# Attention with a mixture of experts on one core: nine probability slots, one more group of lead, and the tanh three groups later

## The edit

The probability slots become nine, numbered over the whole stream; the ninth is a tile of its own, for whose room the gate tile goes (the gate is written into the product tile) and the two product tiles share one of their parts. At the start of a unit 27 score groups and 12 values have been issued instead of 30 and 14, so that scores lead values by three groups instead of two. The tanh stands at the same place of the stream, which is three groups later within its unit. In units where a sweep ends inside one of the two long runs of three values, the runs are cut as 2, 1, 3 or 4, 0, 2. VectorE takes a sweep's output that ends there ahead of the second gate instead of after the hidden tile.

```diff
-NPB = 8
+NPB = 9
-FIRST_VALUES = 14
-FIRST_GROUPS = 2 * FIRST_VALUES + 2
+FIRST_VALUES = 12
+FIRST_GROUPS = 2 * FIRST_VALUES + 3
-TANH_AT = 41
+TANH_AT = 44
+def part_at(u, j):
+    return j if u % 2 else (j + 1) % 3
+def long_gaps(u):
+    stop = -(FIRST_VALUES + u * UNIT_VALUES) % NT
+    return (2, 1, 3) if stop == 2 else (4, 0, 2) if stop == 4 else (3, 0, 3)
...
-        probs = sb("probs", [P, NPB, 2 * QC], f32)
+        probs = sb("probs", [P, NPB - 1, 2 * QC], f32)
-        gate_in = sb("gate_in", [P, CH], f32)
-        prod = [sb(f"prod{b}", [P, 3, CH], f32) for b in range(2)]
+        prod = sb("prod", [P, 5, CH], f32)
+        probs_8 = sb("probs_8", [P, 2 * QC], f32)
+        def prob_at(n):
+            return probs[:, prob_slot(n), :] if prob_slot(n) < NPB - 1 else probs_8[:, :]
+        def prod_of(u):
+            return prod[:, 0:3, :] if u % 2 else prod[:, 2:5, :]
...
             def unit(u):
+                first, late, second = long_gaps(u)
                 next_scores(3)
                 up_both(u, 0)
                 next_scores(3)
-                next_values(3)
+                next_values(first)
                 next_scores(3)
                 up_both(u, 1)
+                next_values(late)
                 next_scores(3)
-                next_values(3)
+                next_values(second)
                 next_scores(3)
...
             value_rows(INNER + 1)
-            next_scores(1)
+            next_scores(2)
...
             for u in range(UNITS):
                 unit(u)
-            next_scores(1)
             for n in range(6):
...
 (VectorE, in each unit)
                 join(u, 2)
+                take_values(m + 4)
                 move_scores(u, 8)
                 if real:
                     gate(u, 1)
                     product(u, 1)
                 if u:
                     hidden(u - 1)
-                take_values(m + 4)
-                if u:
                     hidden_hi(u - 1)
                     hidden_lo(u - 1)
```

More of the change, by code:

```diff
@@ L163, in score_buffer, with prob_slot @@
     return (turn * GH + g) % SB
-def prob_slot(g):
-    return g % NPB
+def prob_slot(n):
+    return n % NPB
 def layer_program(nc, x, wqT, wkT, wvT, gT, gate_b, w1, w3, w2, b13, b2, ident, hones, prefix, ones, steps_c, out):
@@ L215, in layer_program @@
         pos = sb("pos", [P, NT, TOP], u32)
-        tile_f = sb("tile_f", [1, ST], f32)
-        tile_r = sb("tile_r", [1, ST], f32)
         tile_slot = sb("tile_slot", [1, ST], i32)
@@ L221, in layer_program @@
         krow = sb("krow", [1, P + H], f32)
+        tile_f, tile_r = krow[0:1, 0:ST], krow[0:1, ST:2 * ST]
         qbound = sb("qbound", [P, 2], f32)
@@ L911, in values @@
                 for j in range(QCH):
-                    slot = prob_slot(sweep * GS + 2 * kt + j // 2)
+                    slot = prob_at(h * GH + sweep * GS + 2 * kt + j // 2)
                     last = pe.matmul(bank(O_BANK)[VW * j:VW * (j + 1), :], v_head[:, kt, :],
-                                     probs[:, slot, (j % 2) * QC:(j % 2 + 1) * QC], start=(kt == 0), stop=(kt == NT - 1))
+                                     slot[:, (j % 2) * QC:(j % 2 + 1) * QC], start=(kt == 0), stop=(kt == NT - 1))
                 if kt == NT - 1:
@@ L1182, in tanh @@
                     act.wait_ge(s_hlo, u)
-                nc.scalar.activation(hid[:, :, 0:width(u)], prod[u % 2][:, :, 0:width(u)], ACT.Tanh).then_inc(s_tanh, 1)
+                nc.scalar.activation(hid[:, :, 0:width(u)], prod_of(u)[:, :, 0:width(u)], ACT.Tanh).then_inc(s_tanh, 1)
             for h in range(H):
@@ L1197, in _ @@
                         act.wait_ge(s_moved, moved_up_to(h * GH + g))
-                        nc.scalar.activation(probs[:, prob_slot(g), :], probs[:, prob_slot(g), :], ACT.Exp,
+                        nc.scalar.activation(prob_at(h * GH + g), prob_at(h * GH + g), ACT.Exp,
                                              scale=ENERGY_SCALE).then_inc(s_exp, 1)
@@ L1201, in _ @@
                         act.wait_ge(s_scores, h * GH + (g + 2))
-                        pair = probs[:, prob_slot(g):prob_slot(g) + 2, :].rearrange("p a n -> p (a n)")
+                        pair = probs[:, prob_slot(h * GH + g):prob_slot(h * GH + g) + 2, :].rearrange("p a n -> p (a n)")
                         nc.scalar.activation(pair, bank(2 * score_buffer(h, g), 4), ACT.Exp, scale=ENERGY_SCALE).then_inc(s_exp, 2)
@@ L1205, in _ @@
                         act.wait_ge(s_scores, h * GH + (g + 1))
-                        nc.scalar.activation(probs[:, prob_slot(g), :], bank(2 * score_buffer(h, g), 2), ACT.Exp,
+                        nc.scalar.activation(prob_at(h * GH + g), bank(2 * score_buffer(h, g), 2), ACT.Exp,
                                              scale=ENERGY_SCALE).then_inc(s_exp, 1)
@@ L1668, in gate @@
                 dve.wait_ge(s_ab, 3 * u + j + 1)
-                V.tensor_scalar(gate_in[0:FT[j], 0:width(u)], f_half(0)[0:FT[j], 0:width(u)], bias_sb[0:FT[j], u % 2, j:j + 1], 0.5,
+                V.tensor_scalar(prod_of(u)[0:FT[j], part_at(u, j), 0:width(u)], f_half(0)[0:FT[j], 0:width(u)], bias_sb[0:FT[j], u % 2, j:j + 1], 0.5,
                                 ALU.add, ALU.mult).then_inc(s_gin, 1)
@@ L1673, in product @@
                 dve.wait_ge(s_gin, 3 * u + j + 1)
-                V.scalar_tensor_tensor(prod[u % 2][0:FT[j], j, 0:width(u)], f_half(1)[0:FT[j], 0:width(u)], bias_sb[0:FT[j], u % 2, 3 + j:4 + j],
-                                       gate_in[0:FT[j], 0:width(u)], ALU.add, ALU.mult).then_inc(s_prod, 1)
+                part = prod_of(u)[0:FT[j], part_at(u, j), 0:width(u)]
+                V.scalar_tensor_tensor(part, f_half(1)[0:FT[j], 0:width(u)], bias_sb[0:FT[j], u % 2, 3 + j:4 + j],
+                                       part, ALU.add, ALU.mult).then_inc(s_prod, 1)
             def hidden(u):
                 dve.wait_ge(s_tanh, u + 1)
-                V.scalar_tensor_tensor(hid[:, :, 0:width(u)], hid[:, :, 0:width(u)], 1.0, prod[u % 2][:, :, 0:width(u)], ALU.add, ALU.mult).then_inc(s_hid, 1)
+                V.scalar_tensor_tensor(hid[:, :, 0:width(u)], hid[:, :, 0:width(u)], 1.0, prod_of(u)[:, :, 0:width(u)], ALU.add, ALU.mult).then_inc(s_hid, 1)
             def hidden_hi(u):
                 dve.wait_ge(s_hid, u + 1)
-                own = slice(0, width(u))
-                V.tensor_copy(hid_hi[:, 0:2, own], hid[:, 0:2, own])
-                V.tensor_copy(hid_hi[0:FT[2], 2, own], hid[0:FT[2], 2, own]).then_inc(s_hhi, 1)
+                own, first, last = slice(0, width(u)), part_at(u, 0), part_at(u, 2)
+                V.tensor_copy(hid_hi[:, 0:2, own], hid[:, first:first + 2, own])
+                V.tensor_copy(hid_hi[0:FT[2], 2, own], hid[0:FT[2], last, own]).then_inc(s_hhi, 1)
             def hidden_lo(u):
                 dve.wait_ge(s_hhi, u + 1)
-                own = slice(0, width(u))
-                V.tensor_tensor(hid_lo[:, 0:2, own], hid[:, 0:2, own], hid_hi[:, 0:2, own].bitcast(f32), ALU.subtract)
-                V.tensor_tensor(hid_lo[0:FT[2], 2, own], hid[0:FT[2], 2, own], hid_hi[0:FT[2], 2, own].bitcast(f32),
+                own, first, last = slice(0, width(u)), part_at(u, 0), part_at(u, 2)
+                V.tensor_tensor(hid_lo[:, 0:2, own], hid[:, first:first + 2, own], hid_hi[:, 0:2, own].bitcast(f32), ALU.subtract)
+                V.tensor_tensor(hid_lo[0:FT[2], 2, own], hid[0:FT[2], last, own], hid_hi[0:FT[2], 2, own].bitcast(f32),
                                 ALU.subtract).then_inc(s_hlo, 1)
@@ L1783, in move_scores @@
                 dve.wait_ge(s_scores, n + 1)
-                V.tensor_copy(probs[:, prob_slot(g), :], bank(2 * score_buffer(h, g), 2)).then_inc(s_moved, 1)
-            for half in range(2):
-                V.memset(prod[half][FT[2]:P, 2, :], 0.0)
+                V.tensor_copy(prob_at(h * GH + g), bank(2 * score_buffer(h, g), 2)).then_inc(s_moved, 1)
+            V.memset(prod[FT[2]:P, 2, :], 0.0)
             V.memset(hid_hi[FT[2]:FT[2] + 1, 2, :].bitcast(f32), 1.0)
```

## The program it belongs to

```python
xn = layernorm(x)
q, k, v = heads(xn @ Wq.T), heads(xn @ Wk.T), heads(xn @ Wv.T)      # 16 heads of 16
attn = softmax(einsum('bqhd,bkhd->bhqk', q, k) / sqrt(256)) @ v
scores = softmax(xn @ gate_w.T); idx = top_k(scores + gate_b, 2)
expert(x) = silu((x @ w1 + b1) * (x @ w3 + b3)) @ w2 + b2           # 256 -> 352 -> 256
out = x + attn + sum_k scores[idx_k] * expert_idx_k(xn) + shared_expert(xn)
```

## Baseline

| what | value |
|---|---|
| median of 3 runs | 2091.04 us (2090.17 to 2092.35) |
| profiled execution, own time | 2090.63 us |
| span of that execution | 2088.7 us |
| TensorE busy | 2060.6 us (99%) |
| ScalarE busy | 2001.1 us (96%) |
| VectorE busy | 1376.5 us (66%) |
| ScalarE idle before a plain exponential (L1206) | 49.4 us, 48.4 of it ended by scores (L900) |
| TensorE idle before values (L913), ended by the output transpose (L1628) | 4.4 us in 5 waits |
| granted TensorE clock, mean | 1.00 |

### Profiler output for the unedited kernel

One profiled execution on the slowest core, in us unless ns is written; L12 is line 12 of the kernel. 1 busy time (PEld: TensorE's weight loads), 2 busy tenths in 40 slices (PEclk: granted clock), 3 DMA queues, 4 the chain that ended last, 5 costly groups with the idle time before them and its releaser, 6 DMA issues.

```text
span 2088.7 us, 38791 instructions
## 1 busy us (share of the span) xinstructions
PE 2060.6 (99%) x15722; PEld 968.7 (46%) x15722; DVE 1376.5 (66%) x2038; ACT 2001.1 (96%) x2122; POOL 253.1 (12%) x260
## 2 busy tenths in 40 slices
PE   8999999999999999999999999999999999999998
PEld 6734444444444444444444444444444444444442
DVE  8554666576766666767676767666767665677772
ACT  6799999999999999999999999999999999999998
POOL 0306764000000000000000000000000000033320
PEclk9999999999999999999999999999999999999999
DMA  8874443222231213132222231313132222132322
GB/s 291 287 255 118 119 135 105 61 54 74 60 81 51 79 52 85 52 80 60 66 60 74 62 79 52 86 47 81 52 81 60 73 60 68 57 113 82 112 66 68
DMA packets 223354, 187.83 MB, mean 90 GB/s; under 512 B 110471, under 2 KB 192190, under 8 KB 223174
## 3 DMA queue, kind: packets, MB, share of 16 engines
q1 hardware_dynamic: 209350, 148.68, 25.5%
q0 software_dynamic: 12496, 36.34, 5.4%
q10 hardware_dynamic: 1328, 0.33, 0.1%
HBM read 130.21 MB, written 55.05 MB: 89 GB/s over the span
## 4 chain that ended last, share of the span: by engine, by line
PE 84%; ACT 10%; DVE 4%; DMA 1%; issue 1%; SPq 0%; DVEq 0%; ACTq 0%
PE PS L913 40%; PE PS L900 26%; PE PS L925 12%; ACT probs L1206 6%; PE PS L937 6%; ACT probs L1198 2%; ACT probs L1203 1%; DVE probs L1784 1%; DMA qk_parts<-part_a 1%; DVE stats L1332 0%; DVE probs L1356 0%; DVE o_t L1628 0%; DVE x_parts L1368 0%; PE PS L804 0%; DMA resid<-in_x 0%
## 5 line engine op out<-in xcount | busy, mean ns | idle before, releaser
L1206 ACT ACTIVATE probs<-PS 128x1024 f32<-128x1024 f32 x1359 | 1311.8, 1051 | 49.4 <-PE PS L900 48.4
L913 PE MATMUL PS<-probs,v_head 128*32 128x512 f32 x8192 | 984.5, 599 | 8.4 <-DVE o_t L1628 4.4
L1784 DVE COPY probs<-PS 128x1024 f32<-128x1024 f32 x477 | 583.5, 1223 | 451.3 <-PE PS L900 450.1
L900 PE MATMUL PS<-q_ring,k_stack 50*128 50x512 f32 x4096 | 676.2, 431 | 7.9 <-ACT probs L1206 3.6
L900 PEld LDWEIGHTS PS<-q_ring,k_stack 50*128 50x128 f32 x4096 | 335.0, 184 | 482.7 <-ACT probs L1206 315.0
L1198 ACT ACTIVATE probs<-probs 128x1024 f32<-128x1024 f32 x477 | 517.4, 1085 | 1.5 <-DVE probs L1784 0.8
L913 PEld LDWEIGHTS PS<-probs,v_head 128*32 128x32 f32 x8192 | 210.7, 109 | 521.7 <-issue 391.7
L1203 ACT ACTIVATE probs<-PS 128x2048 f32<-128x2048 f32 x106 | 201.3, 1899 | 0.2 <-PE PS L900 0.2
L925 PE MATMUL PS<-x_hi,w_hi 128*128 128x256 f32 (+9 forms) x660 | 199.2, 302 | 0.0
L1278 POOL DMA_DIRECT2D slot_y<-y_sb x39 | 27.9, 716 | 1378.4 <-DVE y_sb L1739 1342.9
L925 PE MATMUL PS<-x_hi,w_lo 128*128 128x256 f32 (+9 forms) x660 | 184.1, 279 | 0.0
(11 more groups left out here) (202 smaller groups left out, 1292.9 us busy)
## 6 DMA issues: line engine op xcount, KB each, us to landing
w_raw<-in_w SPq DMA_DIRECT2D x110, 352.0 KB
k_stack<-qk_parts SPq DMA_DIRECT2D x120, 128.0 KB
w_raw<-in_w SPq DMA_DIRECT2D x55, 256.0 KB
q_ring<-qk_parts SPq DMA_DIRECT2D x372, 32.0 KB
qk_parts<-part_a SPq DMA_DIRECT2D x20, 512.0 KB, 4.9
slot_x<-early_sq SPq DMA_DIRECT2D x39, 256.0 KB, 3.5
slot_in<-slot_x SPq DMA_DIRECT2D x156, 64.0 KB, 2.5
slot_y<-y_sb POOLq DMA_DIRECT2D x39, 256.0 KB, 2.5
```

The source lines that it names most:

```text
L900: last = pe.matmul(bank(2 * score_buffer(turn, g) + r), k_stack[rows, kt * P:(kt + 1) * P], q_ring[rows, sweep, i * QC:(i + 1) * QC], star ...
L913: last = pe.matmul(bank(O_BANK)[VW * j:VW * (j + 1), :], v_head[:, kt, :], probs[:, slot, (j % 2) * QC:(j % 2 + 1) * QC], start=(kt == 0), ...
L1206: nc.scalar.activation(probs[:, prob_slot(g), :], bank(2 * score_buffer(h, g), 2), ACT.Exp, scale=ENERGY_SCALE).then_inc(s_exp, 1)
L1784: V.tensor_copy(probs[:, prob_slot(g), :], bank(2 * score_buffer(h, g), 2)).then_inc(s_moved, 1)
```

## On the chip

Change in run time: +0.58%.

The changed kernel took 2103.10 us (median of 5 runs, 2101.91 to 2105.32) against 2091.04 us before: the ratio is 1.0058, with a 95% interval of 1.0044 to 1.0073, so it became slower by about 12 us.

What follows compares the result with a forecast made beforehand. The prediction took TensorE as pace-setter, ScalarE nearly balanced. Waits of 0.20 us over 55 units (11 us) plus 4 us at sweep ends made 15 at best, 12 kept: 2079 us, between 2069 and 2091 eight times in ten.

Steps and rivals of the forecast that it cites:

- What bounds the kernel: Whole unit: TensorE, busy 34.72 of 34.73 us, sets the pace; ScalarE has only 0.67 us to spare.
- The tanh: Scores after the second up-projection: tanh three groups later no longer stands before the exponentials freeing their buffers, giving 0.09 us.
- the two waits that the prediction named: Scores after the second up-projection (1.05 us against 0.96) and last values of the unit (2.03 against 1.92).
- The lead of three: Last values of the unit: no longer ask for an exponential just being made, giving 0.11 us.
- such a return: A wait removed from a near-balanced pair of engines often returns at another score buffer; 12 us kept of 15.
- Sweep ends: Output transpose holding values back (4.4 us) should mostly go, another 4 us; splitting values as 2, 1, 3 costs some tenths.
- The way to slower: Down-projection: later tanh delays the hidden tile; a 0.5 us wait each unit costs 27 us, about 2104 us; slower 0.11.
- The reason given against this path: VectorE: tanh ends well before it reaches the hidden tile, behind gate and product, so most of the shift is absorbed.
- The slack of 0.90 us: Between the end of the hidden tile's low half, 1047.06 us, and the down-projection's start, 1047.96 us.
- the 15 us at best: Whole kernel: sum of the hidden waits, 11 us over 55 units, and the output transpose, another 4 us.
- the 12 that the prediction kept: Whole kernel: gain kept out of 15 us at best, giving 2079 us.
- 0.5 us a unit: TensorE's supposed wait for the hidden tile in each unit; its 27 us would more than eat the gain.

## Looking back

### Why the prediction was wrong

The main cause of the outcome is the tanh three groups later. It costs 15.3 us: with the tanh alone put back into the changed kernel it took 2087.8 us instead of 2103.1, and with the tanh alone moved in the kernel before, that one took 2106.5 us instead of 2090.9. The rest of the change gains 3.1 us, as the first of these pairs shows against 2090.9 us.

**What bounds the kernel: half right.** The prediction took TensorE as the pace-setter, because it was busy for 34.72 of 34.73 us in a unit, and ScalarE as having 0.67 us to spare. Neither engine does other work after the change, yet the unit takes 35.00 us: the two pass the pace to each other. In the changed kernel the chain of work that ended last runs from the seventh group's scores through 6.4 us of ScalarE work, the tanh among it, and back to TensorE. The tanh lies on this chain in 49 of the 55 units, before in one, and ScalarE's share of it over the span rose from 10% to 29%. The Trainium skill, "Trainium Kernel Development and Optimization", Performance Expectations, says that matmul busy time is a bad metric for how close a kernel is to roofline, because matmuls are pipelined. The trace agrees: TensorE reads 99% busy in the kernel of 2091 us and in that of 2103 us, and of the new wait of 0.37 us a unit some 0.27 us count as busy.

**The tanh: the step that failed.** The prediction said that the tanh, three groups later, no longer stands before the exponentials that free the buffers of one score block, and gave that 0.09 us a unit. That wait did go (1.05 us became 0.97). What the prediction left out is what the tanh stands in front of in its new place. There it holds up groups ten to twelve, whose buffers the scores ahead of the down-projection need, and that block grew from 0.96 to 1.33 us. Nor did it see that the old place was cheap: behind the sixth group ScalarE has to wait for the scores of the seventh anyway, a gap of 0.28 us that the tanh filled and that now stands open.

In an ordinary unit ScalarE's idle time grew from 0.67 to 0.92 us: the gap ahead of the seventh group is new, one of the same size ahead of the thirteenth closed, and the one ahead of the sixteenth grew by 0.25 us, as its scores come behind the delayed down-projection. That unit grew by 0.27 us (34.73 to 35.00): 0.37 us were lost ahead of the down-projection and about 0.1 us elsewhere, and the two waits that the prediction named gave back 0.20. Not every unit loses the same. Against the changed kernel with the tanh put back, 35 of 54 stretches from one tanh to the next are 0.16 to 0.29 us longer (8.6 of 16.8 us in the profiled executions), and six are 1.1 to 1.7 us longer (7.5 us). In the one of these that was followed the gap ahead of the seventh group is itself longer, 1.14 us with the tanh behind it and 0.41 us with the tanh ahead. With the tanh one group behind the gap instead of three the kernel took 2107.3 us, no better: of the three places measured, the one ahead of the gap is cheap and both behind it are dear.

The Trainium skill, "PSUM — Partial Sum Buffer", Engine vs sequencer instructions, calls ScalarE's queue strictly first-in, first-out. The trace agrees: the tanh starts at 1047.35 us and the tenth group at 1048.08, though the block with its scores was done by 1047.52, so all that stands behind the tanh moves back by 0.73 us.

**The lead of three: mis-sized.** The prediction gave 0.11 us a unit, 6 us in all, for the last values no longer waiting for an exponential. The values did stop waiting (2.03 us became 1.92), but nine slots and the lead alone took 2091.6 us, a ratio of 1.0001 (0.9992 to 1.0011): nothing. The wait came back at score blocks: in that kernel the blocks behind the first two up-projections took 1.00 and 1.09 us where the kernel before had 0.97 and 1.05, and the unit took 34.74 us, as before. A reading that fits is that a deeper queue of finished probabilities lets TensorE arrive earlier at the score buffers, of which there are still three; no run with more of them tests it. The prediction had allowed for such a return with 3 us.

**Sweep ends: right.** It expected some 4 us from the output transpose no longer holding values back. That wait went from 4.4 us to 0.2, and the adapted runs with the earlier taking of the output are worth 3.75 us together (2087.8 against 2091.6 us without them, tanh in its old place).

**The way to slower: the right instruction, the wrong path.** The strongest way to slower named the later tanh too, and 2104 us, but through the hidden tile and a wait at the down-projection. The low half of the hidden tile ended at 1050.89 us, before the last scores ahead of the down-projection began at 1050.99, so it was late for nothing in this unit; over the whole span the row of TensorE's waits for it shows 0.5 us. The reason given against this path, that the tanh ends well before VectorE reaches the hidden tile, did not hold: VectorE now waits for the tanh 33.7 us in 52 places, against 3.4 us in one before. The slack of 0.90 us took this up, and little was left. Without the wait within it, the score block ahead of the down-projection would have ended near 1051.05 us (1050.16 and the undisturbed 0.89, an estimate), only 0.16 us behind the low half. VectorE's wait is not what costs the time either: with the tanh behind the seventh group it is down to 1.9 us in one place, and the kernel took 2107.3 us. The 2104 us were 2091 less the 15 us at best plus 27 (with the 12 that the prediction kept they would be 2106), and 0.5 us a unit had no row behind it. That the time is near 2104 us is chance.

Of the 12.2 us against 2090.9, the lead makes 0.7 (within noise), the sweep ends give 3.75 back and the tanh costs 15.3. These are the steps of one path from the kernel before to the changed one, so they add up whatever they measure; the test apart from them is the tanh moved alone in the kernel before, 15.6 us. What makes five of the six dearest stretches so long is not traced.

### What to carry to other kernels

Where two engines run almost in balance in a fixed order, judge a moved instruction twice: by what it no longer stands in front of, and by what it stands in front of now. First look for the gap on its engine: the cheapest of the three places measured here is directly ahead of an idle that is there anyway, and the two past it cost 15 us and more. Places ahead of the later gaps, at the thirteenth and the sixteenth group, were not measured. A deeper buffer at one end of a ring need not help: nine slots instead of eight gained nothing here, and TensorE's wait moved to the score buffers, of which there were three as before.

### What the runs showed that was not expected

Waits of up to 0.37 us on TensorE left no idle row: they show as a block's length (1.33 us against 0.96), and most of their time counts as busy: TensorE's busy time grew by 12.5 us (2060.6 to 2073.1 us) with as many matmuls. The idle time that the page gives ahead of the score matmuls grew by 9.3 us (7.9 to 17.2 us), less than the 12.1 us by which the kernel slowed, and that ahead of the values fell by 7.0 us (8.4 to 1.4 us). A gap of 0.28 us on ScalarE decided about 0.25 us in an ordinary unit (35.00 against 34.75 us), and more than 1 us in six of the 54 stretches from tanh to tanh; with the tanh one group behind the gap instead of three, the unit was even longer (35.14 us).
